# Four pieces of the right side in a buffer of their own, nine groups of bands held, six batches of averages

### What is the reference?

```python
def reference(x, L0_conv_kernel):               # (16, 112, 112, 256), (3, 3, 256, 1)
    sign = lambda v: where(v >= 0, 1, -1)
    g = x.reshape(16, 112, 112, 32, 8)
    n = (g - mean(g, axis=(1, 2, 4))) / sqrt(var(g, axis=(1, 2, 4)) + 1e-5)
    return x + depthwise_conv(sign(n.reshape(x.shape)), sign(L0_conv_kernel), padding='SAME')
```

### Which lines change?

Four of the 14 pieces of a right side are loaded into a new buffer, `waiting`, as soon as that buffer is free; the other ten go into the slot as before. ScalarE sums the left side, the waiting pieces and the rest as three parts, and copies the waiting pieces into the slot afterwards. GpSimd adds the first two parts of the sums. The early stores of half pieces go away, except in the last right side. With the space that `waiting` takes, the bands of 9 groups are held in place of 14, so GpSimd builds 23 a side. The averages are made in six batches in place of nine. At the start, the taps come by one transfer and TensorE spreads their signs over the partitions, where 13 broadcast transfers did it. The loops over images become straight programs.

```diff
 CW = SW // PIECES
 STORE_LEAD = 3
-EARLY = 4
+AHEAD = 4
+AHEAD_COLS = AHEAD * CW
 PAIR = 2
 PAIRS = GROUPS // PAIR
 HALF_PAIRS = PAIRS // HALVES
 PC = PAIR * GC
 STEPS = SIDES * PAIRS
-HELD_PAIRS = 7
-HELD = PAIR * HELD_PAIRS
+PARTS = 3
+SUMS = PARTS * GROUPS
+HELD = 9
 BUILDS = GROUPS - HELD
-SUMS = SIDES * GROUPS
 LEAD = 2
-BATCHES = ((0, 1), (1, 2), (2, 3), (3, 4), (4, 6), (6, 8), (8, 10), (10, 13), (13, 16))
-AFTER_STEP = (None, None, 0, 0, 1, 2, 3, 5, 8)
+BATCHES = ((0, 1), (1, 2), (2, 4), (4, 7), (7, 11), (11, 16))
+AFTER_STEP = (None, None, 0, 1, 3, 6)
 FIRST_BATCHES = 2
...
             def load(i, side, k):
                 rows = LOAD_ROWS if i < IMAGES - 1 else H
                 cols, at = piece(side, k)
-                landed = (left_loaded[i % ROUND] if side == 0 else edge_loaded if k == 0 else right_loaded)
-                sp.dma_start(slots[0:rows, slot_of(i, side), cols, :],
-                             x_rows[i * H:i * H + rows, at, :]).then_inc(landed, 16)
+                if side == 1 and k < AHEAD:
+                    landing, landed = waiting[0:rows, k * CW:(k + 1) * CW, :], waiting_loaded
+                else:
+                    landing = slots[0:rows, slot_of(i, side), cols, :]
+                    landed = left_loaded[i % ROUND] if side == 0 else right_loaded
+                sp.dma_start(landing, x_rows[i * H:i * H + rows, at, :]).then_inc(landed, 16)
+            def load_edge(i):
+                sp.dma_start(slots[0:H, slot_of(i, 1), 0, :],
+                             x_rows[i * H:(i + 1) * H, SW - 1, :]).then_inc(edge_loaded, 16)
...
-            def turn(i, side, ahead, halves=0):
-                sp.wait_ge(added, STEPS * i + PAIRS * (side + 1))
+            def load_ahead(i):
+                sp.wait_ge(moved, i)
+                for k in range(AHEAD):
+                    load(i, 1, k)
+            def turn_left(i):
+                sp.wait_ge(added, STEPS * i + PAIRS)
+                order = [*range(AHEAD, PIECES), *range(AHEAD)]
                 for k in range(PIECES + STORE_LEAD):
                     if k < PIECES:
-                        store(i, side, k, half(side, 1) if k < halves else slice(0, C))
+                        store(i, 0, order[k])
+                    n = AHEAD + k - STORE_LEAD
+                    if AHEAD <= n < PIECES and i + 1 < IMAGES:
+                        sp.wait_ge(stored[0][n], 16 * (i + 1))
+                        if n + 1 < PIECES:
+                            sp.wait_ge(stored[0][n + 1], 16 * (i + 1))
+                        load(i + 1, 1, n)
+            def turn_right(i):
+                sp.wait_ge(added, STEPS * (i + 1))
+                for k in range(PIECES + STORE_LEAD):
+                    if k < PIECES:
+                        store(i, 1, k)
                     n = k - STORE_LEAD
-                    if n >= 0 and ahead < IMAGES:
-                        sp.wait_ge(stored[side][n], stored_so_far(i, side, n))
-                        if side == 0 and n + 1 < PIECES:
-                            sp.wait_ge(stored[side][n + 1], stored_so_far(i, side, n + 1))
-                        load(ahead, 1 - side, n)
-            load(0, 0, 0)
...
-                                 ).then_inc(taps_loaded, 16)
+                    if n == 0:
+                        sp.wait_ge(stored[0][0], 16 * (i + 1))
+                        load_edge(i + 1)
+                    if n >= 0 and i + 2 < IMAGES:
+                        sp.wait_ge(stored[1][n], 16 * (i + 1))
+                        load(i + 2, 0, n)
+            def last_right(i):
+                for half in range(HALVES):
+                    sp.wait_ge(added, STEPS * i + PAIRS + (half + 1) * HALF_PAIRS)
+                    first = C // HALVES * (1 - half)
+                    for k in range(PIECES):
+                        store(i, 1, k, slice(first, first + C // HALVES))
+            sp.dma_start(taps, kern_rows).then_inc(taps_loaded, 16)
             for i, side in ((0, 0), (0, 1), (1, 0)):
-                for k in range(1 if (i, side) == (0, 0) else 0, PIECES):
+                if slot_of(i, side) == SLOTS - 1:
+                    sp.wait_ge(taps_spread, PERIOD)
+                    sp.wait_ge(mask_step, MASK_STEPS)
+                for k in range(PIECES):
                     load(i, side, k)
+            load_edge(0)
             for i in range(IMAGES):
-                early(i, 0, EARLY)
-                turn(i, 0, i + 1, EARLY)
-                last = PIECES if i == IMAGES - 1 else 0
-                if last:
-                    early(i, 1, last)
-                turn(i, 1, i + 2, last)
+                if i + 1 < IMAGES:
+                    load_ahead(i + 1)
+                turn_left(i)
+                if i + 1 < IMAGES:
+                    turn_right(i)
...
         def _(pool):
-            nc.gpsimd.memset(taps[:, 0:PERIOD // 2, :], 0.0).then_inc(taps_cleared, 1)
+            nc.gpsimd.memset(all_places, 0.0).then_inc(places_step, 1)
...
+            pool.wait_ge(places_step, 5)
+            nc.gpsimd.tensor_copy(place_ones, all_places, saturate=False).then_inc(places_step, 1)
...
-            pool.wait_ge(pattern_step, 5 + TAPS)
+            for copied in pattern_copied:
+                pool.wait_ge(copied, PERIOD // 2)
...
+            def add_parts(i):
+                pool.wait_ge(sums_ready, i * SUMS + 2 * GROUPS)
+                nc.gpsimd.tensor_tensor(sums[:, 0, :], sums[:, 0, :], sums[:, 1, :], ALU.add
+                                        ).then_inc(parts_added, 1)
             def image(i):
+                add_parts(i)
                 for side in range(SIDES):
-                    for t in range(PAIRS - HELD_PAIRS):
-                        pool.wait_ge(conv_ready, i * STEPS + side * PAIRS + t + 1)
-                        q = step_of(side * PAIRS + t + HELD_PAIRS)[1]
-                        for k in range(PAIR):
-                            build(q * PAIR + k)
+                    for n in range(BUILDS):
+                        if n % PAIR == 0:
+                            pool.wait_ge(conv_ready, i * STEPS + side * PAIRS + n // PAIR + 1)
+                        build(GROUPS - 1 - HELD - n if side else HELD + n)
...
         @block.scalar
         def _(act):
-            def side_sums(i, j, side):
-                if i is not None:
+            def part_sums(part, values):
+                for g in range(GROUPS):
+                    here = values[:, :, g * GC:(g + 1) * GC]
+                    nc.scalar.activation(here, here, ACT.Copy, accum_out=sums[:, part, g:g + 1]
+                                         ).then_inc(sums_ready, 1)
+            def image(i, j, round_, after_first=True):
+                left, right = slots[0:H, slot_of(j, 0)], slots[0:H, slot_of(j, 1)]
+                act.wait_ge(left_loaded[j], 16 * PIECES * (round_ + 1))
+                if after_first:
                     act.wait_ge(averages_ready, i * len(BATCHES))
-                for g in range(GROUPS):
-                    here = slots[0:H, slot_of(j, side), columns(side), g * GC:(g + 1) * GC]
-                    nc.scalar.activation(here, here, ACT.Copy, accum_out=sums[:, side, g:g + 1]
-                                         ).then_inc(sums_ready, 1)
...
+                act.wait_ge(waiting_loaded, 16 * AHEAD * (i + 1))
                 act.wait_ge(sums_ready, i * SUMS + GROUPS)
...
+                nc.scalar.copy(left[:, SW, :], waiting[0:H, 0, :]).then_inc(edges_saved, 1)
                 act.wait_ge(edges_saved, i + 1)
-                side_sums(None, j, 1)
...
+                act.wait_ge(right_loaded, 16 * (PIECES - AHEAD) * (i + 1))
+                part_sums(2, right[:, 1 + AHEAD_COLS:, :])
+                if after_first:
+                    for k in range(AHEAD + 1):
+                        act.wait_ge(stored[0][k], 16 * i)
+                act.wait_ge(sums_ready, i * SUMS + 2 * GROUPS)
+                nc.scalar.copy(right[:, 1:1 + AHEAD_COLS, :], waiting[0:H, :, :]).then_inc(moved, 1)
+            for x in range(1, PERIOD, 2):
+                act.wait_ge(taps_spread, x + 1)
+                nc.scalar.copy(pattern_places(x), spread_taps(x), saturate=False).then_inc(pattern_copied[1], 1)
+            for i in range(IMAGES):
+                image(i, i % ROUND, i // ROUND, after_first=i > 0)
...
+            pe.wait_ge(places_step, 6)
+            pe.wait_ge(signs_step, 3)
+            for x in range(PERIOD):
+                if x >= CONV_BUFS:
+                    pe.wait_ge(pattern_copied[(x - CONV_BUFS) % 2], (x - CONV_BUFS) // 2 + 1)
+                for first, end in ((0, 2 * C), (2 * C, TC)):
+                    spread = nc.tensor.matmul(conv[x % CONV_BUFS][0:ROWS, first:end],
+                                              place_ones[:, x, 0:ROWS], signs[:, first:end],
+                                              start=True, stop=True)
+                spread.then_inc(taps_spread, 1)
...
+            def part_averages(i, b, part):
```

(138 more changed lines are left out.)

50 lines of the change are left out of this document (10 added, 40 removed).

### What does the profiler show before the change?

The page is one execution under the profiler, slowest core; times in us unless marked ns, Lnnn a source line. Parts: engine busy times, 40 slices in busy tenths (PEclk is TensorE's granted clock), DMA queues, the critical chain, the costliest instruction groups (busy, mean ns, idle before and its releaser), DMA issues.

```text
span 1391.6 us, 58028 instructions
## 1 busy us (share of the span) xinstructions
PE 917.0 (66%) x25152; PEld 888.0 (64%) x25152; DVE 1060.6 (76%) x1033; ACT 589.3 (42%) x2081; POOL 775.1 (56%) x611
## 2 busy tenths in 40 slices
PE   0384866758667675875758668675875748666684
PEld 0374866658567575865758667574875748666673
DVE  4296896858878696895958869696895959868695
ACT  0960545524355441445525355441545525355310
POOL 2673664626666363664636656364664636656383
PEclk9998897978979897796977969798796977968798
DMA  8939989798998989989898997989989798997949
GB/s 244 409 109 361 375 297 366 265 359 310 345 389 277 367 288 359 369 280 358 281 357 321 336 380 268 362 302 372 373 277 375 266 353 326 342 353 231 331 148 271
DMA packets 184641, 443.71 MB, mean 319 GB/s; under 512 B 15737, under 2 KB 85625, under 8 KB 184393
## 3 DMA queue, kind: packets, MB, share of 16 engines
q1 hardware_dynamic: 184284, 439.66, 88.1%
q10 hardware_dynamic: 108, 0.29, 0.2%
HBM read 234.37 MB, written 205.52 MB: 316 GB/s over the span
## 4 chain that ended last, share of the span: by engine, by line
DMA 42%; PE 31%; issue 10%; DVE 9%; SPq 4%; ACT 3%; DVEq 0%; ACTq 0%
DMA out_dram<-slots 33%; PE conv L371 26%; DMA slots<-x_dram 9%; PE averages L344 5%; DVE slots L456 5%; DVE flags L447 4%; ACT slots L305 3%; SPq L158 3%; SPq L163 1%; SPq L203 1%; DVE bands L411 0%; SPq L191 0%; DVEq L73 0%; ACT slots L316 0%; DVEq L442 0%
## 5 line engine op out<-in xcount | busy, mean ns | idle before, releaser
L278 POOL TENSOR_TENSOR bands<-pattern,word_mask 124x672 int32<-124x672 int32 x590 | 765.8, 1336 | 592.3 <-PE conv L371 569.0
L371 PE MATMUL conv<-flags,bands 124*128 124x56 fp8e4 (+1 forms) x24576 | 839.2, 197 | 253.3 <-issue 180.6
L371 PEld LDWEIGHTS conv<-flags,bands 124*128 124x128 fp8e4 x24576 | 813.6, 103 | 279.1 <-issue 277.2
L305 ACT ACTIVATE slots<-slots 112x448 f32<-112x448 f32 x1024 | 573.6, 562 | 723.9 <-DMA slots<-x_dram 719.0
L447 DVE TENSOR_TENSOR flags<-slots,averages 112x912 fp8e4<-112x912 f32 x512 | 558.1, 1098 | 165.3 <-PE averages L344 165.0
L456 DVE TENSOR_TENSOR slots<-slots,conv 112x896 f32<-112x896 f32 x512 | 552.9, 1083 | 132.3 <-PE conv L371 131.2
L344 PE MATMUL averages<-sums,averager 112*112 112x2 f32 (+2 forms) x576 | 109.2, 295 | 205.3 <-ACT slots L305 183.6
L344 PEld LDWEIGHTS averages<-sums,averager 112*112 112x112 f32 x576 | 100.2, 252 | 208.5 <-ACT slots L305 130.4
L305 ACT ACTIVATION_READ_ACCUMULATOR slots<-slots 112x1 f32 x1024 | 191.8, 187 | 0.0
L415 DVE TENSOR_SCALAR bands<-bands 124x6144 f32<-124x6144 f32 x1 | 3.4, 3360 | 17.2 <-DMA bands<-kern_dram 17.2
L316 ACT COPY slots<-slots 112x256 f32<-112x256 f32 x16 | 6.5, 405 | 7.6 <-DMA slots<-x_dram 7.1
(11 more groups left out here) (15 smaller groups left out, 2.2 us busy)
## 6 DMA issues: line engine op xcount, KB each, us to landing
slots<-x_dram SPq DMA_DIRECT2D x420, 512.0 KB, 6.8
out_dram<-slots SPq DMA_DIRECT2D x370, 448.0 KB, 7.6
out_dram<-slots SPq DMA_DIRECT2D x156, 224.0 KB, 4.1
slots<-x_dram SPq DMA_DIRECT2D x28, 448.0 KB, 6.7
bands<-kern_dram SPq DMA_DIRECT2D x6, 126.0 KB
bands<-kern_dram ACTq DMA_DIRECT2D x3, 96.0 KB
bands<-kern_dram SPq DMA_DIRECT2D x2, 84.0 KB
bands<-kern_dram SPq DMA_DIRECT2D x2, 42.0 KB
```

The lines of the kernel that those rows point to most:

```text
L278: nc.gpsimd.tensor_tensor(dst, src, msk, ALU.mult).then_inc(bands_ready, 1)
L305: nc.scalar.activation(here, here, ACT.Copy, accum_out=sums[:, side, g:g + 1]).then_inc(sums_ready, 1)
L371: product = nc.tensor.matmul(sums_to[:, lo:hi], bands[:, at:at + FULL], moving[:, lo + off:hi + off], start=dw == 1, stop=dw == 2)
```

### How long did it take before?

| | |
|---|---|
| time, median of 3 runs | 1389.01 us (1384.61 to 1393.19) |
| time of the profiled execution | 1393.32 us |
| its span | 1391.6 us |
| PE / DVE / ACT / POOL busy | 66% / 76% / 42% / 56% |
| chain that ended last | DMA 42%, PE 31%, issue 10%, DVE 9%, queue of SP 4%, ACT 3% |
| HBM read, written | 234.37 MB, 205.52 MB |
| mean rate of the DMA engines | 319 GB/s |

### What was expected?

An 83.1 us loop per image, left-side compute and turnover in series, was taken as the bound. Loads (5.5 us) and averages (1.5) save about 7, giving 76; over fourteen repeats 98 us, 89 kept: 1300 us, between 1268 and 1345.

### Did it help?

Run time went down by 6.7%.

The changed kernel takes 1295.88 us (median of 4 runs, 1291.98 to 1299.03), the kernel before 1387.27 us in the runs beside it: a ratio of 0.9334 [0.9292, 0.9376]. The span of the profiled execution goes from 1391.6 to 1292.8 us, by 98.8, where the medians differ by 91.4: the profiled execution of the kernel before took 1393.32 us, as long as the longest of its timed runs.

A forecast was written before the change was run, and what follows sets the result against it.

The forecast's parts named there:

- The loop of left side and turnover in series, 42 and 41 us: Each image: about 42 us of compute, then 41 us of turnover, in series, bound it at 83.1 us.
- The four loads, 5.5 us by their bytes: Before the turnover: four of fourteen loads, 2.1 MB, move into the hole, saving 5.5 us an image at 381 GB/s.
- Fewer averages, 1.5 us of the left side: Coarser batches drop a third of 36 averaging matmuls per image, mostly ahead of the left side's steps: 1.5 us.
- The transfers then allow little more: Whole image: 76 us is not far above the 71 us that its 27 MB need at 381 GB/s.
- GpSimd pays, and it just fits: GpSimd: 46 builds an image, not 36; each side's 23 take 30.7 us, fitting a side of some 34 to 36.
- The stronger counter-case: Builds fall behind, sides take 42 us each: 87 us per image, 1450 us; chance of slower by over 1%: 0.07.
- The first and last images gain less: First and last images: less gain than the about 7 us of the others; no size given.

### Why the prediction came out right, and where its steps did not

An image of these kernels is its left side, from the landing of its last load to the last addition into the left half, and the turnover, from there to the landing of the next image's last load. Beside the turnover the compute goes on with the right side, while the queue stores the finished left half and loads the next right half into its place, in 14 pieces.

The main cause of the gain: four of the fourteen loads of the next right side now run while the left side is still being computed, in the hole of 7 us where the transfers used to stand nearly still. With these loads put back into the turnover, each load waiting for a store two places before as in both kernels, and with all else of the change kept, the kernel took 1395.4 us, level with the kernel before (1.0015 [0.9973, 1.0057]); with two of the four ahead it took 1321.5 us, with four 1295.9. The turnover went from 43.0 to 38.1 and 35.5 us.

**The loop of left side and turnover in series, 42 and 41 us: right for the kernel before, and no longer the whole of the changed one.** There the parts are 41.9 and 35.5 us, but the right side's convolution, 36.1 us, now ends behind the next landing in 10 of 14 images, where in the kernel before it ended 2.7 to 11.4 us ahead, and the next image's convolution waits for it. So two things bind the changed kernel at once, the transfers and TensorE's work through both sides.

**The four loads, 5.5 us by their bytes: right in size, by two errors that cancel, which is luck.** The turnover fell from 41.2 to 35.5 us, by 5.7. But loading ahead was worth 7.5 us (43.0 to 35.5 with nothing else changed), because the old turnover was no matter of bytes alone: each load waited for a store that went out only two places before, and with the loads put back at that pace five such stores stood in line, each 4.9 to 7.5 us in landing. With the loads put back, but each waiting for a store three places before, the turnover was 39.7 us in place of 43.0, with all fourteen loads in it, and the kernel took 1349.2 us in place of 1395.4. Against that stands a term that the prediction left out: four half pieces of each left side (four, not eight as the description of the kernel before has it) used to be stored in the hole, and the change gives that up. In the old kernel without these half stores, with the fewer averages and without loops, the turnover was 43.1 in place of 41.2 us. 7.5 less 1.9 is 5.6.

**Fewer averages, 1.5 us of the left side: right in size, then mostly given back.** With fewer averages, no half stores and no loops, but no waiting buffer, the left side fell from 42.5 to 40.7 us, by 1.8 (no run separates the three); in the changed kernel with nothing loaded ahead at the old pace it was 40.9. With four loads ahead it is 41.9, and the 1.0 us between is the mean time by which the right side before it overruns the landing.

In all, an image takes 77.4 us, where 76 was forecast. What the prediction lacked is that the right side would grow, from 33.6 to 36.1 us. The builds are not the reason: with five of 23 nearly empty, left and right stayed at 41.7 and 36.6. What grew is TensorE's pauses, from 14.7 to 17.7 us an image. Most of it, 2.4 us, lies within 6 us of the end of the left side, where the hole used to be: with nothing loaded ahead the transfers' share was 0.03 in the 6 us before that end and 0.84 in the 6 us behind it, with pauses of 0.2 and 0.5 us; in the changed kernel the share is 1.00 and 0.99, with pauses of 1.1 and 2.0 (means of 14 images).

The chain of the changed kernel shows the pauses (start, us, what), and at its end how a landing, at 659.99, no longer ends the wait, but the right side's last addition:

```profile
609.10 4.92 PE conv L431 x123
614.02 1.10 issue
615.12 3.60 PE conv L431 x125
618.72 2.50 issue
621.22 3.67 PE conv L431 x127
624.89 2.38 issue
627.27 4.93 PE conv L431 x126
...
654.68 1.63 issue
656.31 4.18 PE conv L431 x101
660.49 0.02 issue
660.51 0.95 DVE slots L504
```

After some 125 products, each with its weight load, TensorE stands for 1 to 2.5 us, and the groups start 6.0 to 6.1 us apart whether their products took 3.60 us (granted clock 1.00, 2.4 GHz) or 4.92 (0.65, a mix of 2.4 and 1.2 GHz). The Trainium skill, "Runtime: NRT & Kernel Launch", section Instruction fetch mechanics, says that an engine's instructions are fetched by DMA in blocks of 256 and that crossing into the next block is mostly hidden. The count agrees (two instructions for each of 125 products); that the cost is hidden does not, here.

The traces tie the pauses to transfers of instructions. The page of the changed kernel has 199 packets in its instruction queue, 16 KB each, one for every 251 products and weight loads. Between the second landing and the last TensorE pauses 112 times for more than 0.8 us, and in each of the 112 such a packet ended 1.2 to 1.6 us before the engine went on. The next packet then starts late where the transfers are busy: over the traces of all eight kernels, 3.8 us behind the pause (median of 600) where their share was 1.0 or more until then, and 1.3 us (median of 43) where it was under 0.3. So a full queue of transfers also holds up TensorE's instructions. An estimate from these rows: 12.4 packets an image, at 6.1 us each if every one had to be waited for, are 76 of the 77.4 us.

**"The transfers then allow little more": the share agrees, the reason does not.** The prediction set 27 MB at 381 GB/s, 71 us, as what is near. The share did rise to 0.97. But with loads of 112 rows in place of 128, 6% fewer bytes, the share was 0.96 and the kernel slower, 1328.3 us; at the start of the run, where loads go alone, they moved 290 GB/s in place of 410 at the same share of 1.03. What fills the share is how transfers are shaped and not bytes alone. The return diminishes here as the share nears one and the right side becomes as long as the turnover: the first two pieces ahead brought 74 us, at a share that rose from 0.89 to 0.95, the next two 26, from there to 0.97.

**GpSimd pays, and it just fits: right.** The stronger counter-case, sides of 42 us set by the builds, did not occur: with a fifth of the builds taken away the kernel took 1293.1 us, 3 us less, which the intervals do not separate from nothing. Only the last image is slower by the builds, by 5 us over its two sides.

**"The first and last images gain less": wrong for the first.** 15.3 us came before the second landing. The prediction named the single transfer of the taps, but gave it no time. In the kernel before, the queue sends the first load at 0.8 us and the other thirteen of the first left side from 12.9 us on, behind its transfers of taps; the changed kernel sends all fourteen from 1.2 us on, and the first left side's pieces are there at 21.5 in place of 37.8. 8 us of that are left when the first left side is done, and the rest is the first turnover, 34.1 us in place of 41.8. 4.4 us are lost again at the end.

So the time, 1295.9 us, came out 4 us under the forecast of 1300 by terms that happened to make up for each other: the fourteen repeats gained 87.8 us where 98 were reckoned, of which 89 were kept, the first image 15.3 where none were reckoned, and the end lost 4.4 (in the spans of the two profiled executions; by the medians 91.4 us in all, against the 89 kept).

### What carries over to other kernels?

Where a buffer must be emptied before it can be filled, look at what the transfers do just before the turnover: a share near zero there is time into which a few loads to another buffer can go, and each load so moved also drops out of the chain of landings. It is not quite free: here the quiet time had also let TensorE's instructions through, and without it the right side grew by 2.5 us, until it was as long as the turnover. So look, too, at what stands beside the turnover and how much room it has. Count the waits in the chain and not only the bytes: with all loads in the turnover, letting each trail the stores by one more place was worth 46 us, at the same bytes. When an experiment undoes part of a change, see whether the order of waits came along with it.

### What did the runs show of the hardware that was not expected?

Loads of 112 rows (448 KB) were no quicker than loads of 128 rows (512 KB) of which 16 are never used: 7.1 against 7.0 us to landing for the slots, 9.0 against 6.7 for the waiting buffer, and 1328.3 against 1295.9 us for the kernel. Where loads go alone, at the start, they moved 290 against 410 GB/s, and a packet of 4 KB took 226 against 161 ns. The Trainium skill, "DMA: Bandwidth & Descriptors", section Rules for kernel authors, asks for 128 partitions and at least 1 MiB in one transfer for the highest rate. As to the partitions these rates agree; no run here has transfers of 1 MiB.

TensorE's pauses between groups of some 125 products are, by the traces, waits for its instructions: in all eight of them together, each of the 816 pauses over 0.8 us between the second landing and the last has a 16 KB packet of the instruction queue that ended 1.0 to 1.8 us before the engine went on, which a moment taken at random would have in about one case of eight (12.4 packets in 77 us). These packets come later where the data transfers are busy (3.8 against 1.3 us behind a pause), so the quiet 7 us before the old turnover also gave TensorE a start without pauses: in the first 6 us behind the end of the left side, the kernel before had 0.0 us of pauses and a granted clock of 1.00 (2.4 GHz), the changed kernel 2.0 us and 0.92 (means of 14 images).
